# A Strassen-like kernel: the product A22 N4 of an even and an odd pair together, by seven products of quarter blocks

## The edit

From pair 4 on, P4 of an even and an odd pair together is also made of seven products of quarter blocks. `group_1` and `group_2` get an argument g: g = 0 is P2 of both pairs, in the even pair as before, and g = 1 is P4 of both pairs, in the odd pair: `group_1` behind P1, `group_2` between P6 and P7. `product(6, ...)` goes from both pairs, and prod_done counts five products per pair. The finals of Z11 move from the middle of P4 into the middle of P3 in the even pair. Z21 no longer lies in one bank: of an even pair it is copied to z21_a (the tile that is then stored) and gets the small products added there, of an odd pair it is summed into p2_b. N4's quarters, their sums and their high and low parts are made once, behind pair 3. The sums of the blocks for g = 1 are made on POOL, and the loads of x_raw[1] move from the even pair's step to the odd pair's, behind the reads of its second half.

The diff, cut to its core: TensorE, then a buffer's wait and the orders of ScalarE, then those of VectorE.

```diff
+            def group_1(i, g):
+                p1, p5, p2, p6 = SMALL_TABLES[g][0:4]
+                if not (isinstance(i, int) and i == 1):
+                    pe.wait_ge(p2_added, at_four(i, g))
+                pe.wait_ge(y_lo_ready, at_y(i, g) + A12_)
+                small_product(d_ps, 0, A12_, 0, p1, True)
+                pe.wait_ge(y_lo_ready, at_y(i, g) + S1_)
+                pe.wait_ge(small_lo_ready, 7 if g else 1)
+                small_product(c_ps, 1, S1_, 0, p5, True)
+                small_product(c_ps, 0, A12_, 1, p2, False)
+                pe.wait_ge(y_lo_ready, at_y(i, g) + S2_)
+                pe.wait_ge(small_lo_ready, 7 if g else 3)
+                small_product(d_ps, 1, S2_, 0, p6, False)
+            def group_2(p, i, g):
+                p3, p7, p4 = SMALL_TABLES[g][4:7]
+                pe.wait_ge(p2_copied, at_two(i, g) + 1)
+                if g == 0:
+                    pe.wait_ge(xa_lo_ready, 2 * p + 2)
+                    pe.wait_ge(b_sel_loaded[0], 64 * (p + 1))
+                    low_rank(c_ps, 0, 0).then_inc(lr11_done, 1)
+                pe.wait_ge(y_lo_ready, at_y(i, g) + S4_)
+                small_product(c_ps, 1, S4_, 0, p3, False)
+                pe.wait_ge(y_lo_ready, at_y(i, g) + S3_)
+                pe.wait_ge(p2_added, at_four(i, g) + 3)
+                small_product(d_ps, 0, S3_, 0, p7, False)
+                pe.wait_ge(y_lo_ready, at_y(i, g) + A22_)
+                pe.wait_ge(small_lo_ready, 8 if g else 4)
+                small_product(d_ps, 1, A22_, 0, p4, False)
...
-                product(1, p, 1, lambda: final_z21(p), third=first)
+                    group_1(i, 0)
+                product(1, p, 1, lambda: final_z21(p))
                 pe.wait_ge(m1_ready, p + 1)
-                product(2, p, 1, third=first)
+                product(2, p, 1)
                 if first:
-                    group_1(i)
+                    group_1(i, 0)
                 else:
-                    group_2(p, i)
+                    group_2(p, i, 0)
                 pe.wait_ge(xa_lo_ready, 2 * p + 2)
                 pe.wait_ge(u2_ready, p + 1)
                 pe.wait_ge(b_sel_loaded[1], 64 * (p + 1))
                 low_rank(a_ps[0], 1, 0)
-                product(4, p, 1, third=first)
+                product(4, p, 1)
                 if first:
-                    group_2(p, i)
+                    group_2(p, i, 0)
                 pe.wait_ge(m5_ready, p + 1)
-                product(5, p, 1, third=first)
+                if first:
+                    product(5, p, 1)
+                else:
+                    product(5, p, 1, lambda: final_z11(p))
                 low_rank(b_ps, 0, 1).then_inc(lr12_done, 1)
                 pe.wait_ge(z_sum_ready, 3 * p + 2)
                 low_rank(a_ps[0], 1, 1).then_inc(lr1_done, 1)
-                product(6, p, 1, lambda: final_z11(p), third=first)
+                if first:
+                    product(6, p, 1, lambda: final_z11(p))
                 final_z22(p)
...
+            def odd_pair(p, i):
+                pe.wait_ge(z_lo_ready, 4 * p - 4)
+                product(0, p, 0, lambda: final_z12(p))
+                pe.wait_ge(z_sum_ready, 3 * p)
+                group_1(i, 1)
+                product(1, p, 0)
+                pe.wait_ge(m1_ready, p + 1)
+                product(2, p, 0)
+                group_2(p, i, 1)
+                pe.wait_ge(xa_lo_ready, 2 * p + 2)
+                pe.wait_ge(u2_ready, p + 1)
+                pe.wait_ge(b_sel_loaded[1], 64 * (p + 1))
+                low_rank(a_ps[1], 1, 0)
+                def middle():
+                    final_z21(p)
+                    pe.wait_ge(z21_ready, p - 3)
+                    pe.wait_ge(b_sel_loaded[0], 64 * (p + 1))
+                    low_rank(c_ps, 0, 0, opens=True).then_inc(lr11_done, 1)
+                    pe.wait_ge(m5_ready, p + 1)
+                    low_rank(b_ps, 0, 1).then_inc(lr12_done, 1)
+                product(4, p, 0, middle)
+                product(5, p, 0, lambda: final_z11(p))
+                pe.wait_ge(z_sum_ready, 3 * p + 2)
+                low_rank(a_ps[1], 1, 1).then_inc(lr1_done, 1)
+                final_z22(p)
...
+            def x_high(s, p, slot, nth):
+                if s == 6 and p == 3:
+                    act.wait_ge(small_done, at_small(2, 0))
+                elif not (isinstance(p, int) and p == 1):
+                    act.wait_ge(prod_done, {0: at_pair(p - 1) + 4, 1: at_pair(p - 1) + 5, 2: at_pair(p - 1) + 3,
+                                            4: at_pair(p) + 1, 5: at_pair(p) + 2, 6: at_pair(p)}[s])
                 if s in (0, 3, 6):
...
+            def take_z21(p):
+                act.wait_ge(lr1_done, p)
+                act.wait_ge(stored[Z21], 16 * (p - 1))
+                nc.scalar.copy(z21_a, a_ps[0][:, :]).then_inc(z21_copied, 1)
+            def z21_high(p, src):
+                act.wait_ge(z21_ready, p - 2)
+                act.wait_ge(final_done, 4 * p + Z21 - 1)
+                nc.scalar.copy(z_parts[1][:, 0, :], src).then_inc(z_hi_ready, 1)
...
+            def even_pair(p, i):
+                bank = a_ps[0]
+                y_high(A12_, i, 0)
+                z21_high(p - 1, p2_b[:, :])
+                y_high(S1_, i, 0)
+                out_copy(p - 1, Z22)
+                y_high(S2_, i, 0)
+                take_m1(p, bank)
+                x_high(4, p, 1, i)
+                xa_high(p, 0)
+                y_high(S4_, i, 0)
+                y_high(S3_, i, 0)
+                y_high(A22_, i, 0)
+                keep_p5(p, i, 0)
+                take_m5(p)
+                x_high(5, p, 1, i)
+                wc_high(p)
+                take_u2(p, bank)
+                x_high(2, p + 1, 0, i + 1)
+                x_high(0, p + 1, 0, i + 1)
+                z_high(p, Z11, bank)
+                keep_p4(i, 0)
+                y_high(A12_, i, 1)
+                y_high(S1_, i, 1)
+                z_high(p, Z22, bank)
+                y_high(S2_, i, 1)
+                x_high(1, p + 1, 0, i + 1)
+                z_high(p, Z12, bank)
+                out_copy(p, Z11)
+            def odd_pair(p, i, last=False):
+                bank = a_ps[1]
+                out_copy(p - 1, Z22)
+                take_z21(p)
+                x_high(4, p, 0, i + 1)
+                xa_high(p, 1)
+                y_high(S4_, i, 1)
+                y_high(S3_, i, 1)
+                y_high(A22_, i, 1)
+                keep_p5(p, i, 1)
+                take_m5(p)
+                x_high(5, p, 0, i + 1)
+                take_u2(p, bank)
+                z21_high(p - 1, z21_a)
+                keep_p4(i, 1)
                 if not last:
                     x_high(2, p + 1, 1, i + 1)
+                wc_high(p)
...
+            def sum_z21_even(p, i):
+                dve.wait_ge(small_done, at_small(i, 1) + 5)
+                dve.wait_ge(p2_added, at_four(i, 1) + 2)
+                nc.vector.tensor_tensor(z21_a, c_ps[:, :], z21_a, ALU.add).then_inc(z21_ready, 1)
+            def sum_z21_odd(p, i):
+                dve.wait_ge(lr1_done, p)
+                dve.wait_ge(prod_done, at_pair(p))
+                dve.wait_ge(p2_cleared, 1)
+                dve.wait_ge(p2_added, at_four(i, 0))
+                nc.vector.tensor_tensor(p2_b[:, :], a_ps[1][:, :], p2_b[:, :], ALU.add).then_inc(z21_ready, 1)
+            def z21_low(p, src):
+                dve.wait_ge(z_hi_ready, 4 * p + Z21 + 1)
+                dve.wait_ge(z21_ready, p - 2)
+                nc.vector.tensor_tensor(z_parts[1][:, 1, :], src, z_parts[1][:, 0, :].bitcast(F32), ALU.subtract
+                                        ).then_inc(z_lo_ready, 1)
...
+            def even_pair(p, i):
+                bank = a_ps[0]
+                y_low(A12_, i, 0)
+                sum_z21_odd(p, i)
+                y_low(S1_, i, 0)
+                y_low(S2_, i, 0)
+                z21_low(p - 1, p2_b[:, :])
+                out_copy(p - 1, Z12)
+                x_low(4, p, 1)
+                xa_low(p, 0)
+                y_low(S4_, i, 0)
+                y_low(S3_, i, 0)
+                y_low(A22_, i, 0)
+                add_p1_p6(i, 0)
+                add_p6(i, 0)
+                out_copy(p - 1, Z21)
+                x_low(5, p, 1)
+                x_low(2, p + 1, 0)
+                x_low(0, p + 1, 0)
+                z_sum(p, Z11, bank, i=i)
+                z_low(p, Z11, bank)
+                add_p1_p7(i, 0)
+                y_low(A12_, i, 1)
+                z_sum(p, Z22, bank)
+                y_low(S1_, i, 1)
+                z_low(p, Z22, bank)
+                y_low(S2_, i, 1)
+                x_low(1, p + 1, 0)
+                z_sum(p, Z12, bank)
+                z_low(p, Z12, bank)
+            def odd_pair(p, i, last=False):
+                bank = a_ps[1]
+                x_low(4, p, 0)
+                sum_m1(p, i)
+                out_copy(p - 1, Z12)
+                xa_low(p, 1)
+                y_low(S4_, i, 1)
```

(200 more changed lines are left out.)

335 lines of the change are left out of this document (169 added, 166 removed).

## The computation

```python
w = weights[conditions]
x = x + jnp.einsum('bct,bcd->bdt', x, w)
H = jnp.einsum('btd,od->bto', x, W)
xa = jnp.einsum('btd,brd->btr', x, A_b)
delta = jnp.einsum('btr,bor->bto', xa, B_b) * s_b[:, None, None]
x = x + H + delta
```

## The kernel as it stood

| | us | share of the span |
|---|---|---|
| the profiled execution's own time | 1527.42 | |
| span of the profile | 1525.6 | |
| PE (TensorE matmul) busy | 1518.3 | 100% |
| PEld (weight load) busy | 1275.7 | 84% |
| DVE (VectorE) busy | 943.7 | 62% |
| ACT (ScalarE) busy | 682.9 | 45% |
| POOL (GpSimd) busy | 548.3 | 36% |

### One profiled run, no edit

How to read it: one execution, slowest core, us unless ns; L and a number is a source line. 1 busy time by engine, 2 the same in 40 slices (tenths; PEclk the granted TensorE clock), 3 DMA queues, 4 the chain that set the end, 5 groups by cost and what they waited for, 6 DMA issues and landing times.

```text
span 1525.6 us, 31862 instructions
## 1 busy us (share of the span) xinstructions
PE 1518.3 (100%) x9052; PEld 1275.7 (84%) x9052; DVE 943.7 (62%) x1473; ACT 682.9 (45%) x1395; POOL 548.3 (36%) x568
## 2 busy tenths in 40 slices
PE   9999999999999999999999999999999999999999
PEld 7788888888888888888888888888888888888887
DVE  7975666656656566565566655665656656566564
ACT  6644444434444444444344443444444444444443
POOL 1242434324333333334243432433434333333330
PEclk9999999999999999999999999999999999999999
DMA  8464355453544535455444544355453544534452
GB/s 288 151 187 153 120 160 168 143 167 112 170 154 143 177 125 147 151 163 164 138 134 150 177 144 156 116 166 164 141 170 116 164 151 146 174 129 143 151 155 86
DMA packets 119525, 233.05 MB, mean 153 GB/s; under 512 B 17874, under 2 KB 50900, under 8 KB 119508
## 3 DMA queue, kind: packets, MB, share of 16 engines
q1 hardware_dynamic: 118596, 231.15, 49.0%
q10 hardware_dynamic: 912, 1.70, 0.4%
HBM read 164.10 MB, written 68.68 MB: 153 GB/s over the span
## 4 chain that ended last, share of the span: by engine, by line
PE 97%; DVE 1%; DMA 1%; issue 0%; POOL 0%; ACT 0%; SPq 0%; ACTq 0%; POOLq 0%
PE a_ps L375 44%; PE b_ps L375 22%; PE d_ps L386 6%; PE c_ps L386 4%; PE xa_ps L395 4%; PE out_ps L412 4%; PE out_ps L410 4%; PE out_ps L411 4%; PE a_ps L402 2%; PE b_ps L402 1%; PE c_ps L402 1%; PE a_ps L417 0%; DMA wc_raw<-cond_w_dram 0%; PE b_ps L417 0%; PE d_ps L417 0%
## 5 line engine op out<-in xcount | busy, mean ns | idle before, releaser
L375 PE MATMUL a_ps<-w_parts,x_hi 128*128 128x512 f32 x2016 | 621.3, 389 | 0.2 <-ACT m L773 0.2
L375 PEld LDWEIGHTS a_ps<-w_parts,x_hi 128*128 128x128 f32 x2016 | 378.6, 188 | 77.2 <-ACT m L773 0.6
L375 PE MATMUL a_ps<-w_parts,x_lo 128*128 128x512 f32 x1008 | 392.3, 389 | 0.0
L375 PE MATMUL b_ps<-w_parts,x_hi 128*128 128x512 f32 x1008 | 311.2, 390 | 0.0
L1010 DVE TENSOR_TENSOR x_lo<-x_sum,x_hi 128x512 fp32r<-128x512 f32 x252 | 173.9, 690 | 154.2 <-ACT x_hi L708 154.1
L375 PEld LDWEIGHTS a_ps<-w_parts,x_lo 128*128 128x128 f32 x1008 | 189.3, 188 | 39.8
L375 PEld LDWEIGHTS b_ps<-w_parts,x_hi 128*128 128x128 f32 x1008 | 187.2, 188 | 37.3 <-issue 0.2
L1010 DVE TENSOR_TENSOR x_lo<-x_raw,x_hi 128x512 fp32r<-128x512 f32 x127 | 89.6, 705 | 174.2 <-ACT x_hi L708 174.2
L375 PE MATMUL b_ps<-w_parts,x_lo 128*128 128x512 f32 x504 | 196.1, 389 | 0.0
L708 ACT CAST x_hi<-x_sum 128x512 fp32r<-128x512 f32 x252 | 156.5, 621 | 75.0 <-PE a_ps L375 58.1
L1338 POOL TENSOR_TENSOR wc_raw<-wc_raw,ident 128x128 f32<-128x128 f32 x124 | 55.7, 470 | 338.4 <-DMA wc_raw<-cond_w_dram 338.4
(11 more groups left out here) (135 smaller groups left out, 2275.5 us busy)
## 6 DMA issues: line engine op xcount, KB each, us to landing
b_sel<-b_scratch SPq DMA_DIRECT2D x508, 128.0 KB, 3.0
x_raw<-x_t_dram SPq DMA_DIRECT2D x63, 1024.0 KB, 5.1
out_dram<-out_a SPq DMA_DIRECT2D x128, 256.0 KB, 2.4
out_dram<-out_b SPq DMA_DIRECT2D x127, 256.0 KB, 3.5
a_sel<-a_t_dram SPq DMA_DIRECT2D x128, 128.0 KB, 4.8
wc_raw<-cond_w_dram SPq DMA_DIRECT2D x128, 64.0 KB, 3.5
arena<-w_t_dram SPq DMA_DIRECT2D x4, 512.0 KB, 7.3
arena<-w_t_dram ACTq DMA_DIRECT2D x4, 256.0 KB, 5.1
```

What stands on the lines that cost most here:

```text
L375: mm = nc.tensor.matmul(bank[:, :], lhs[home[s]][:, t], w_parts[s][:, v, k, :], start=OPENS[s] and k == 0 and v == 0 and lhs is x_hi, stop ...
```

## Timing with the edit

Slower: a run takes 25.5% more time than it did.

The kernel takes 1916.24 us (median; four executions, 1909.34 to 1927.18) where the kernel before took 1527.55 us in the same session: a ratio of 1.255, 95% interval 1.249 to 1.262. It is slower, as forecast, but twice as much as forecast, and outside the range of 1650 to 1765 us.

The account below looks back on a forecast made before the run. It took TensorE to bound the kernel, busy for practically the whole span. Waits of 6.8 us less 0.4 us saved per couple, 30 x 6.4 = 192 us, gave 1720 us, between 1650 and 1765, with a 0.96 chance of slower.

Parts of the forecast that it names:

- the first mechanism: Both pairs: P4 had covered the preparation of finals; without it Z11 starts 1.36 us after P7, before its operands are ready.
- Z21's wait: Odd pair: Z21 waits for P7's neighbours, the copy behind the last small product, a cast, x_lo and z_lo, 0.8 us.
- waits for finals: All finals of a couple: TensorE's waits total 6.8 us per couple, over thirty couples.
- Z22 and Z12: Finals after Z11: even pair 0.8 us and 1.0 us of wait behind added y_lo and x_lo; odd pair 1.4 us.
- The saving of the arithmetic: Per couple: two products out, 5.44 us, seven small ones in, 5.04 us; saves 30 x 0.40 = 12 us.
- Z11, the finals behind P7: Z11 queues behind the next pair's first left block: TensorE waits 2.1 us per even pair, 0.7 us per odd pair.
- What a wait costs beyond its length: TensorE behind each wait: the prediction added waits at their length only, with no term for restarts or a lower clock.

## Review

### Why the prediction was wrong in size

The forecast was 1720 us, between 1650 and 1765; measured were 1916 us. The direction was right, and so was the first mechanism, that P4 had covered the preparation of the finals. Two steps of the sum failed: a wait was counted at its length alone, and Z21's wait was put at 0.8 us.

In the profiled executions the span grew by 399 us, where 192 were forecast. Of the 207 us between, 45 are waits for finals (249 us where 30 x 6.8 = 204 were forecast): Z21's were 80 us longer than forecast and the others 35 us shorter, which hid part of the miss. Nearly all of the other 162 us is what the waits cost beyond their length, a term that the prediction put at nothing.

**The main cause.** P4 of each pair had covered TensorE while ScalarE and VectorE prepared the finals; without it the finals of Z11, Z22 and Z12 come 2.7 us or more earlier behind P7, while the lists of these two engines still serve the next pair's operands first, and the change also moved the load of x_raw[1] to a place where ten transfers of SyncE's list go out ahead of it. Four kernels with the change's arithmetic separate the two. In two of them ScalarE issues the load instead of SyncE, and in two the sums, casts and z_lo of the finals stand ahead of the next pair's operands in the lists:

| us | load late (as changed) | load early, on ScalarE's queue |
|---|---|---|
| lists as changed | 1916.2 | 1789.0 |
| all finals first in the lists | 1690.3 | 1573.3 |

The order of the lists is worth 226 us with the load late and 216 us with it early; the load is worth 127 and 117 us. Together they are 343 of the 389 us lost.

**The saving of the arithmetic: right.** The prediction counted two products of 2.72 us out and seven small ones in, 5.04 us, a gain of 0.4 us per couple. In the kernel with the load early and all finals first, the four small products behind P1 of an odd pair take 0.71 + 1.44 + 0.72 us and the three behind P6 0.71 + 1.44 us, 5.02 us together. Over the whole trace the matmuls, each at the median step of its shape, are 12 us shorter, as forecast. The gain is real, and small beside the waits.

**Z11, the finals behind P7: right.** The prediction took from the trace that the next pair's first block can only be cast when P7 ends, and that Z11 queues behind it, 2.1 us per even pair and 0.7 us per odd pair. The trace has 2.16 and 0.66 us. Z22 and Z12 it put at 3.2 us per couple together; they are 0.65, 1.20 and 0.43 us, 2.3 us, so these estimates were 0.9 us too high.

**Z21: a step that failed.** The prediction gave Z21 in the odd pair 0.8 us, from the durations of the copy, the cast, the x_lo and the z_lo ahead of it. It took for granted that the sum behind that x_lo was ready. It was not: the load that the sum needs was issued at 1058.63, landed 5.6 us later, and the sums were ready at 1067.1, just after TensorE had come to the middle of P7 (1067.0); the cast, the x_lo and the z_lo still had to follow. The wait was 3.67 us. About half of what it had above 0.8 us was ScalarE waiting 1.41 us for the sums; the other half was the x_lo and the z_lo themselves, 1.08 and 1.74 us instead of 0.69 us each, while GpSimd made the other sums of the late load. The z_lo and the GpSimd sum beside it:

```profile
1068.82 1.74 DVE L1269 TENSOR_TENSOR z_parts<-out_b,z_parts 128x512 fp32r<-128x512 f32 x1
```

```profile
1068.31 1.71 POOL L1608 TENSOR_TENSOR x_sum<-x_raw,x_sum 128x512 f32<-128x512 f32 x1
```

With the load alone moved to ScalarE's queue that z_lo took 0.69 us, the wait was 0.70 us, near the 0.8 us forecast, and the kernel took 1789.0 us. Its waits for finals, 183 us, are less than the 204 forecast, and it still is 69 us above the forecast: the late load is not the whole miss. With only Z21's z_lo put ahead of that x_lo, Z21 hardly waited, but Z11 of the odd pair waited 2.96 us, and the kernel took 1848.8 us: a late operand in an in-order list moves its wait to the next entry. The change showed the moved load, and the rows of SyncE's queue were there to be read; the prediction did not follow that chain.

**What a wait costs beyond its length: the step that failed most.** The prediction added the waits at their length. After a wait of 3.67 us the trace shows matmuls at 0.43 us, later 0.23 us again, and a mean granted clock of 0.90 in the stretch from 1071.0 to 1085.5 us. Behind Z11's wait of 2.16 us the second and third matmul still took 0.24 and 0.23 us, and the next six 2.31 us together. Over the span the clock of 0.937 is about 0.063 x 1925.0 = 121 us of full-speed time, some 14 of them inside the waits. With the load early and all finals first it is 0.998. The two rates of a 512-column matmul are the two levels of TensorE's clock, 1.2 and 2.4 GHz. By the Trainium skill, "TensorE: Matmul & The Clock Gate", section "HAM oscillation — how this bites in real kernels", a kernel that waits for transfers is throttled in the wait and starts its next stretch of matmuls at the low clock; the trace agrees with the 0.43 us behind the wait of 3.67 us. Besides, the first matmul behind a wait takes 0.50 us in the chain where others take 0.23 us, 0.27 us each; the 160 waits for a final make some 43 us of that.

With these prices the sum comes near the kernel with the load alone early: 1525.6 us of span before, less 12 us of arithmetic, plus 183 us of waits, 34 us of lost clock (0.019 x 1788.9) and 44 us for the first matmul behind each of 164 waits is 1775 us; the trace has a span of 1788.9 us, 14 us more.

The trace of the change can also be counted from the start of each matmul to the start of the next, against the median step of its shape at full clock (0.227 us for 512 columns, 0.120 for 256). Of the 399 us, 333 lie in the steps at the finals, 249 of them waits and 84 restarts and low clock; 73 lie in other matmuls at the low clock and 5 in the rest, and 12 go off for the arithmetic.

**What is left.** The kernel with the load early and all finals first still takes 46 us more than the one before, though its arithmetic is 12 us shorter. Its couples take 48.2 us on average, against 47.1 us before, and it is 8 us behind at the start. Counted from start to start as above, the steps at the finals are 52 us longer than the median step, in the kernel before 3 us; all other steps grew by 7 us together. So what is left lies at the finals too: 20 us are listed waits, some 8 us the first matmuls behind these 30 waits, and the rest delays too short for the list, as some first matmuls take 0.34 to 0.49 us in the chain. The weight loads of the first matmuls of the finals (L495) were idle for 75.0 us before them, 53.2 us of it for the z_lo of Z11, Z22 and Z12 (L1315); in the kernel before they were idle for 12.4 us, 0.2 us of it for a z_lo.

```profile
L495 PEld LDWEIGHTS out_ps<-z_parts,wc_hi 128*128 128x128 f32 x255 | 47.7, 187 | 75.0 <-DVE z_parts L1315 53.2
```

Which entry of the lists still holds these finals back is not shown; no run moved it.

### What to carry to other kernels

Work that is taken off the limiting engine was also time for the others: before counting a saving, list what each following wait needs, and let it be ready when the engine now arrives. Follow every moved transfer to its place in the issuing queue, and from its landing through every in-order list that has an entry hanging on it, for the entries behind it wait too. And price a wait of TensorE above its length, with the restart and the clock behind it.

### What the runs showed of the hardware

An operation of VectorE with two operands in SBUF took up to 2.5 times as long while GpSimd ran: the z_lo of Z21 took 1.74 us at 1068.82, while GpSimd's sum ran from 1068.31 to 1070.02, and a z_lo of that shape took 0.69 us where GpSimd was idle (at 1044.66). By the Trainium skill, "GPSIMD Engine Reference", section "1. Specifications", GpSimd's interfaces to SBUF are shared with VectorE and contended by its instructions with two SBUF inputs; the trace agrees with these two durations. In the same trace 409 VectorE operations of 128 x 512 with two SBUF operands met no GpSimd instruction and took 0.67 to 0.70 us; of 138 that met one throughout, half took over 1.09 us. Those with an operand in PSUM took 0.67 to 0.69 us either way.

The clock's loss was not in step with the waits: with Z11 alone put first the waits for finals fell by 27% (249.4 to 182.9 us), and the lost clock from 121 us (0.063 x 1925.0) to 30 us (0.017 x 1771.0), though Z21 still waited 2.78 us in the couple read. At least as much of that run's gain came from the clock as from the waits.
